# A recommendation tower on one core: the last phase with its first layer by chunk over four banks and its second by input block

### Which function is being tuned?

```python
e = jnp.stack([tbl_0[ids[:, 0]], ..., tbl_25[ids[:, 25]]], axis=1)
combined = jnp.concatenate([dense[:, None, :], e], axis=1)      # 2048 x 27 x 128
interactions = jnp.einsum('bfd,bgd->bfg', combined, combined)
z = jnp.concatenate([dense, interactions[:, TRIU_I, TRIU_J]], axis=1)   # 128 + 351
h = jnp.concatenate([z, dense], axis=1)
h = jnp.maximum(h @ W_top1 + b_top1, 0.0)    # 607 -> 512
h = jnp.maximum(h @ W_top2 + b_top2, 0.0)    # 512 -> 256
return h @ W_top3                            # 256 -> 1
```

### What was edited?

It touches the last phase only. The four writes of the last tile's products go two to SyncE's queue and two to ScalarE's, where they are issued before the split of the dense columns. The first layer runs input chunk by input chunk, the dense chunk first, over four output blocks in banks 0 to 3, and each block is released alone. ScalarE and VectorE empty blocks one by one. The second layer runs by input block into banks 4 and 5, and its two output blocks are emptied by ScalarE and by VectorE. The store's four pieces go two to each of the same two queues.

```diff
@@ -84,6 +84,7 @@
 
 
 FIRST_LAYER_BANK, H2_BANK, Y_BANK, PRODUCT_BANK = 0, 0, 1, 2
+LAST_H2_BANK = 4
 
 
 def quarters_done(T, q):
@@ -251,19 +252,24 @@
 
             return ps[:, 2 * k + x // 2, NS * (x % 2):NS * (x % 2) + NS]
 
-        def h1_half(m):
+        def h1_half(n, m):
+
+            if n == PHASES - 1:
+                return ps[:, FIRST_LAYER_BANK + m, 0:NS]
             return ps[:, FIRST_LAYER_BANK + m // 2, NS * (m % 2):NS * (m % 2) + NS]
 
-        def h2_half(m):
+        def h2_half(n, m):
+            if n == PHASES - 1:
+                return ps[:, LAST_H2_BANK + m, 0:NS]
             return ps[:, H2_BANK, NS * m:NS * m + NS]
 
         block = ctx.enter_context(nc.Block())
 
-        def write_products(engine, T):
+        def write_products(engine, T, ps=range(4)):
 
             engine.wait_ge(s_prod[V], 2 * (T + 1))
             engine.wait_ge(s_prod[S], 2 * (T + 1))
-            for p in range(4):
+            for p in ps:
                 engine.dma_start(z[T // TP, 4 * (T % TP) + p].rearrange("r c g -> r (c g)"),
                                  prod[64 * (p // 2) + p % 2:64 * (p // 2) + M:2, p % 2].rearrange("r c g -> r (c g)")).then_inc(s_z, 16)
 
@@ -330,7 +336,7 @@
                 if n + 1 < PHASES:
                     load_wide(sp, n + 1)
                 for T in range(TP * n, TP * n + TP):
-                    write_products(sp, T)
+                    write_products(sp, T, range(2) if T == TILES - 1 else range(4))
                     if T + RING < TILES:
                         load_dense(T + RING)
                 if n + 1 < PHASES:
@@ -341,7 +347,7 @@
                     read_pairs(sp, n, 1)
             sp.wait_ge(s_y, PHASES)
             to = out.rearrange("(g p t) o -> p g (t o)", p=4, t=TILES)
-            for p in range(4):
+            for p in range(2):
                 sp.dma_start(to[p], y_all[GT * p:GT * p + GT, :]).then_inc(s_out, 16)
             sp.wait_ge(s_out, 64)
 
@@ -453,24 +459,48 @@
                     if n == 0:
                         pe.wait_ge(s_lo, PIECES)
                 for m in ms:
-                    layer(h1_half(m), w1[:, :, 0, m, :], dense_t[:], True, False)
+                    layer(h1_half(n, m), w1[:, :, 0, m, :], dense_t[:], True, False)
                     for k in range(3):
                         if m == 0:
                             pe.wait_ge(s_pairs_lo, 3 * n + k + 1)
-                        last = layer(h1_half(m), w1[0:K1[k], :, k + 1, m, :], pairs_t[0:K1[k], :, k, :], False, k == 2)
+                        last = layer(h1_half(n, m), w1[0:K1[k], :, k + 1, m, :], pairs_t[0:K1[k], :, k, :], False, k == 2)
                     if m % 2:
                         last.then_inc(s_h1_ps, 1)
+
+            def last_layers():
+
+                n = PHASES - 1
+                pe.wait_ge(s_picked, n * NK + NK)
+                pe.wait_ge(s_dense_lo, n + 1)
+                for m in range(M1):
+                    if m >= PRODUCT_BANK:
+                        q = m - PRODUCT_BANK
+                        pe.wait_ge(s_prod[q % 2 == 0], quarters_done(TILES - 1, q))
+                    layer(h1_half(n, m), w1[:, :, 0, m, :], dense_t[:], True, False)
+                for k in range(3):
+                    pe.wait_ge(s_pairs_lo, 3 * n + k + 1)
+                    for m in range(M1):
+                        last = layer(h1_half(n, m), w1[0:K1[k], :, k + 1, m, :], pairs_t[0:K1[k], :, k, :], False, k == 2)
+                        if k == 2:
+                            last.then_inc(s_h1_ps, 1)
+                for k in range(M1):
+                    pe.wait_ge(s_h1_lo, n * M1 + k + 1)
+                    for m in range(M2):
+                        last = layer(h2_half(n, m), w2[:, :, k, m, :], h1[:, :, k, :], k == 0, k == M1 - 1)
+                        if k == M1 - 1:
+                            last.then_inc(s_h2_ps, 1)
+                third_layer(n)
 
             def second_layer(n, mk):
                 for m, k in mk:
                     if m == 0 and k % 2 == 0:
                         pe.wait_ge(s_h1_lo, n * M1 + k + 2)
-                    last = layer(h2_half(m), w2[:, :, k, m, :], h1[:, :, k, :], k == 0, k == M1 - 1)
+                    last = layer(h2_half(n, m), w2[:, :, k, m, :], h1[:, :, k, :], k == 0, k == M1 - 1)
                 if mk[-1] == LAYER2[-1]:
                     last.then_inc(s_h2_ps, 1)
 
             def third_layer(n):
-                pe.wait_ge(s_h2, n + 1)
+                pe.wait_ge(s_h2, n + 1 + (n == PHASES - 1))
                 for t in range(TP):
                     for k in range(M2):
                         last = nc.tensor.matmul(ps[:, Y_BANK, t:t + 1], h2[:, k, t * P:(t + 1) * P], w3[:, k:k + 1],
@@ -516,9 +546,7 @@
                     third_layer(n - 1)
                 multiply(T1, 2)
                 multiply(T1, 3)
-            first_layer(PHASES - 1, range(M1))
-            second_layer(PHASES - 1, LAYER2)
-            third_layer(PHASES - 1)
+            last_layers()
 
         @block.vector
         def _(dve):
@@ -559,8 +587,8 @@
                                             pairs_t[rows, HI, k, :].bitcast(F32), ALU.subtract).then_inc(s_pairs_lo, 1)
 
             def low_h1(n, m):
-                dve.wait_ge(s_h1_hi, n * M1 + m // 2 * 2 + 2)
-                nc.vector.scalar_tensor_tensor(h1[:, LO, m, :], h1_half(m), 0.0, h1[:, HI, m, :].bitcast(F32),
+                dve.wait_ge(s_h1_hi, n * M1 + (m + 1 if n == PHASES - 1 else m // 2 * 2 + 2))
+                nc.vector.scalar_tensor_tensor(h1[:, LO, m, :], h1_half(n, m), 0.0, h1[:, HI, m, :].bitcast(F32),
                                                ALU.max, ALU.subtract).then_inc(s_h1_lo, 1)
 
             def low_dense(n):
@@ -641,6 +669,8 @@
             low_pairs(PHASES - 1)
             for m in range(M1):
                 low_h1(PHASES - 1, m)
+            dve.wait_ge(s_h2_ps, PHASES + 1)
+            nc.vector.tensor_scalar(h2[:, 1, :], h2_half(PHASES - 1, 1), b2[:, 1:2], 0.0, ALU.add, ALU.max).then_inc(s_h2, 1)
             empty_results(PHASES - 1)
 
         @block.scalar
@@ -675,15 +705,16 @@
                     copy(pairs_t[rows, HI, k, :], pairs_f[rows, k, :]).then_inc(s_pairs_hi, 1)
 
             def high_h1(n, m):
-                act.wait_ge(s_h1_ps, n * M1 // 2 + m // 2 + 1)
-                nc.scalar.activation(h1[:, HI, m, :], h1_half(m), ACT.Relu).then_inc(s_h1_hi, 1)
+                act.wait_ge(s_h1_ps, n * M1 // 2 + (m if n == PHASES - 1 else m // 2) + 1)
+                nc.scalar.activation(h1[:, HI, m, :], h1_half(n, m), ACT.Relu).then_inc(s_h1_hi, 1)
 
             def rectify_h2(n):
                 if n == 0:
                     act.wait_ge(s_small, 32)
                 act.wait_ge(s_h2_ps, n + 1)
-                for m in range(M2):
-                    last = nc.scalar.activation(h2[:, m, :], h2_half(m), ACT.Relu, bias=b2[:, m:m + 1])
+
+                for m in range(1 if n == PHASES - 1 else M2):
+                    last = nc.scalar.activation(h2[:, m, :], h2_half(n, m), ACT.Relu, bias=b2[:, m:m + 1])
                 last.then_inc(s_h2, 1)
 
             def high_dense(n):
@@ -751,12 +782,18 @@
                     rectify_h2(n - 1)
                 empty_products(act, copy, S, T1, 0)
                 empty_products(act, copy, S, T1, 2)
+                if n == PHASES - 1:
+                    write_products(act, T1, range(2, 4))
                 high_dense(n)
             read_pairs(act, PHASES - 1, 2)
             high_pairs(PHASES - 1)
             for m in range(M1):
                 high_h1(PHASES - 1, m)
             rectify_h2(PHASES - 1)
+            act.wait_ge(s_y, PHASES)
+            to = out.rearrange("(g p t) o -> p g (t o)", p=4, t=TILES)
+            for p in range(2, 4):
+                act.dma_start(to[p], y_all[GT * p:GT * p + GT, :]).then_inc(s_out, 16)
 
 
 # ---- launch: one core; inputs and outputs as the reference has them ----
```

### What did one profiled run look like?

One profiled execution on the slowest core, in us unless ns is written; L12 is line 12 of the kernel. 1 busy time (PEld: TensorE's weight loads), 2 busy tenths in 40 slices (PEclk: granted clock), 3 DMA queues, 4 the chain that ended last, 5 costly groups with the idle time before them and its releaser, 6 DMA issues.

```text
span 400.2 us, 10136 instructions
## 1 busy us (share of the span) xinstructions
PE 336.2 (84%) x4266; PEld 327.0 (82%) x4266; DVE 216.0 (54%) x374; ACT 109.6 (27%) x216; POOL 279.0 (70%) x263
## 2 busy tenths in 40 slices
PE   3386589998999789999999599989999599999074
PEld 2386579998999789998999599988999599999064
DVE  2789649835684337835683347635783347633110
ACT  4541532223212321223222222233122231233011
POOL 5878777777777777777777778777877777770000
PEclk9999869999999989999999989999999989999668
DMA  8964353342334133333334223332333323211200
GB/s 232 261 164 120 101 178 116 84 125 67 93 95 121 55 94 93 75 117 94 91 74 123 70 73 103 83 104 91 93 79 112 93 58 95 64 54 44 61 10 1
DMA packets 42051, 38.65 MB, mean 97 GB/s; under 512 B 31188, under 2 KB 33364, under 8 KB 42006
## 3 DMA queue, kind: packets, MB, share of 16 engines
q1 hardware_dynamic: 32535, 21.05, 19.0%
q0 software_dynamic: 8192, 16.79, 15.4%
q10 hardware_dynamic: 1279, 0.16, 0.3%
HBM read 32.39 MB, written 5.59 MB: 95 GB/s over the span
## 4 chain that ended last, share of the span: by engine, by line
POOL 69%; issue 20%; PE 5%; DMA 2%; SPq 2%; DVE 0%; ACT 0%; POOLq 0%; ACTq 0%
POOL arrived L363 69%; PE ps L445 3%; SPq L275 1%; PE ps L438 1%; DMA ids_all<-in_ids_dram 1%; DMA arrived<-in_tbl_dram,ids_all 1%; DMA z_scratch<-prod 1%; SPq L267 1%; PE ps_tr L423 1%; PE ps L476 1%; DMA pairs_f<-z_scratch 0%; POOLq L116 0%; DVE h L563 0%; ACT h L679 0%; DVE prod L244 0%
## 5 line engine op out<-in xcount | busy, mean ns | idle before, releaser
L363 POOL DMA_INDIRECT arrived<-in_tbl_dram,ids_all x256 | 278.2, 1087 | 79.9 <-issue 77.7
L405 PE MATMUL ps<-onehot,table 125*128 125x256 f32 x1280 | 158.6, 287 | 13.2 <-DVE table L551 8.8
L405 PEld LDWEIGHTS ps<-onehot,table 125*128 125x128 f32 x1280 | 156.6, 195 | 14.1 <-DVE table L551 13.7
L540 DVE TENSOR_SCALAR onehot<-ids_wide,vocab_f 125x768 fp32r<-125x768 f16 (+1 forms) x192 | 130.3, 679 | 27.4 <-PE ps L405 12.1
L438 PE MATMUL ps<-cols 128*52 128x52 f32 x2048 | 56.4, 217 | 5.7 <-issue 4.4
L438 PEld LDWEIGHTS ps<-cols 128*52 128x52 f32 x2048 | 53.7, 132 | 8.8 <-issue 5.9
L237 DVE COPY cols<-ps_tr 128x384 f32<-128x384 f32 (+1 forms) x40 | 24.5, 613 | 65.0 <-PE ps_tr L423 64.8
L423 PE MATMUL ps_tr<-ident,arrived 128*128 128x128 f32 x272 | 41.6, 292 | 18.1 <-DMA arrived<-in_tbl_dram,ids_all 12.8
L445 PE MATMUL ps<-pairs_t,w 120*128 120x256 f32 (+1 forms) x288 | 42.5, 294 | 16.0 <-DVE pairs_t L558 16.0
L445 PEld LDWEIGHTS ps<-pairs_t,w 120*128 120x128 f32 (+1 forms) x288 | 38.3, 199 | 17.9 <-DVE pairs_t L558 17.9
L423 PEld LDWEIGHTS ps_tr<-ident,arrived 128*128 128x128 f32 x272 | 33.0, 149 | 20.1 <-DMA arrived<-in_tbl_dram,ids_all 13.6
(11 more groups left out here) (43 smaller groups left out, 94.2 us busy)
## 6 DMA issues: line engine op xcount, KB each, us to landing
z_scratch<-prod SPq DMA_DIRECT2D x64, 84.5 KB
ids_wide<-ids_scratch SPq DMA_DIRECT2D x7, 640.0 KB, 4.0
arrived<-in_tbl_dram,ids_all POOLq DMA_INDIRECT x256
raw_a<-in_tbl_dram SPq DMA_DIRECT2D x4, 448.0 KB
arrived<-in_r_dense_features_dram SPq DMA_DIRECT2D x16, 64.0 KB, 2.6
raw_b<-in_tbl_dram SPq DMA_DIRECT2D x2, 448.0 KB
raw_d<-in_tbl_dram SPq DMA_DIRECT2D x2, 448.0 KB
arrived<-in_tbl_dram SPq DMA_DIRECT2D x2, 448.0 KB
```

The source lines that it names most:

```text
L363: pool.indirect_dma_start(arrived[:, T % RING, a, :], None, tables[f], bass.IndirectOffsetOnAxis(ids_all[:, T, f:f + 1], 0)).then_inc(s_ro ...
L405: last = nc.tensor.matmul(group_half(k, x), table[0:VP, FIRST_OF[k] + x, part, q * D:(q + 1) * D], onehot[0:VP, e % OH, x, :], start=(q == ...
L540: nc.vector.tensor_scalar(onehot[0:VP, e % OH, 0:count, :], ids_wide[0:VP, FIRST_OF[k]:FIRST_OF[k] + count, :], vocab_f[0:VP, q:q + 1], No ...
```

### How long did it take before?

| | before |
|---|---|
| time, median of 3 runs (lowest to highest) | 401.84 us (401.37 to 402.16) |
| time of the profiled execution | 401.99 us |
| its span in the profile | 400.2 us |
| TensorE matmul busy | 336.2 us (84%) |
| GpSimd busy | 279.0 us (70%) |
| VectorE busy | 216.0 us (54%) |
| ScalarE busy | 109.6 us (27%) |
| chain that ended last: GpSimd's gathers | 69% |

### Did it help?

Change in run time: -1.0%.

| | before | after |
|---|---|---|
| time, median of 7 runs each (lowest to highest) | 402.16 us (401.37 to 403.47) | 398.21 us (397.30 to 400.24) |
| ratio, 95% interval | | 0.9898 (0.9875 to 0.9922) |
| time and span of the profiled execution | 401.99, 400.2 us | 397.92, 396.1 us |

The change made the kernel 1.0% faster, 4.1 us on the 401.84 us of before, against 4.9 forecast; the time lies in the range.

A forecast was written before the change was run, and what follows sets the result against it. Behind the last product block one chain with no engine saturated sets the end: writes, reads, split, three layers, store. Gains 1.5 + 1.3 + 0.7 + 0.4 + 0.9 = 4.8, nearly 4.9 us, from 401.84 give 396.9 us, range 395.5 to 398.6.

The forecast's parts named there:

- Dense matmuls ahead of the pairs: First layer: all 12 dense matmuls run before the second pair chunk's split, about 30 of 42 remain; 12 fewer give 1.3 us.
- Half clock for about 4.6 us after the pairs: First layer: TensorE regains full clock some 4.6 us after the pairs arrive, as before; until then matmuls cost nearly twice 0.14 us.
- No stop between the layers: Second layer by input block: 24 matmuls run without the stop for emptying in pairs, 3.3 us against 3.9; 0.7 us gained.
- Emptying the second layer on two engines: Second layer's two output blocks, 0.84 us one behind the other on ScalarE, half overlap on two engines; 0.4 us gained.
- Stores on two queues: Final store: four issues take 1.73 us; two per queue gain 0.9 us.
- the writes: Last tile's four product writes to DRAM, two on each of two queues instead of four on one; 1.5 us gained.
- the last issue comes two slots earlier: Product writes: each takes 0.73 us of its queue, so two per queue bring the last issue 1.5 us forward.
- The strongest way to the other side: Tail: TensorE at half clock to the end, about 5 us, and writes gaining nothing on rate-sharing queues: 403 us; slower 0.04.

### Why the prediction held, and where its terms were off

The prediction was 396.9 us, 4.9 below before, in a range of 395.5 to 398.6. Measured were 398.21 us against 402.16 before, a ratio of 0.9898 or 4.1 us. The direction and the chain were right: behind the last product copy the end is set by writes, reads, split, three layers and store in a row.

**The main cause is the layers.** With their new order alone, writes and stores left on one queue, the kernel took 0.77% less (3.1 us); with the two queues alone 0.33% less (1.3 us); together 1.02%. In the traces of before and of the layers alone, both with the full clock 4.6 us behind the first pair matmul, the stretch from there to the third layer went from 12.9 to 10.2 us. That is 2.7 us, the larger part of the gain.

**Dense matmuls ahead of the pairs: 1.3 us forecast, 1.4 measured** from the first pair matmul to the first layer's end, 7.99 to 6.63 us. The forecast took twelve matmuls fewer behind the second chunk; at its own price of 0.14 us they would be 1.7 us, and it shows no working for 1.3, so that the figure came so close is in part luck. The trace before has 45 matmuls behind the first pair matmul, the one after 36; nine at 0.124 us, the step from start to start at full clock, are 1.1 us. The wait for the second chunk, now filled with the first chunk's other blocks, can be the rest: before, the fourth matmul was due at 383.53 us and started at 384.11, which is 2.7 matmuls at half clock, an estimated 0.3 us, less 0.1 because the clock returned 0.2 us later after the change. That the dense matmuls are the larger part is read from the traces. Putting nine of them back among the pairs gave 398.60 us, a ratio to before of 0.9903 against 0.9898, which cannot settle it.

**Half clock for about 4.6 us after the pairs: right in size, wrong as a constant.** After the change TensorE ran at 1.2 GHz (granted clock 0.50) until 4.8 us behind the first pair matmul, then at 2.4. That before and after agree so well is luck: in seven traces, one of each of seven kernels, it took 3.5 to 6.9 us. Keeping TensorE busy with matmuls that no one reads, so that the granted clock was 1.00 when the pairs came, brought the 60 matmuls of the first two layers from 9.65 to 7.58 us and the time from 398.2 to 396.4 us (from 0.9898 to 0.9826 of before). The Trainium skill, "TensorE: Matmul & The Clock Gate", Part 1, gives the start-to-start time as the columns over 1.2 GHz at the low level and over 2.4 GHz plus 2.5 ns at the high one; for 256 columns that makes, as estimates, 0.213 and 0.109 us. The first agrees with the 0.213 us measured; the second is too low here, where these matmuls, each with its own weights, took 0.124 us at full clock.

**No stop between the layers: 0.7 us forecast, 0.9 measured, by another mechanism.** The prediction credited the second layer's order by input block, and priced a matmul at 0.14 us where 0.124 is measured, which makes its 24 matmuls 0.3 us too long. With the second layer put back to output blocks and everything else as changed, the time was 398.07 us and the 24 matmuls had no gap. What is left to remove the stop is that the first layer's blocks are released and emptied one by one: the last one is split 0.9 us after the first layer's end and, in the order by output block, first needed after nine matmuls, 1.1 us. Before, the last two were released together and TensorE stood idle for 0.8 us. This is read from the timelines; a kernel with the blocks released in pairs again was not run.

**Emptying the second layer on two engines: 0.4 us forecast and measured** (0.93 to 0.57 us from its last matmul to the third layer). **Stores on two queues: 0.9 forecast, 0.7 measured** (3.16 to 2.43 us from the first issue to the end).

**The term that failed is the writes: 1.5 us forecast, 0.7 measured** from the last product copy to the first read. The step "the last issue comes two slots earlier" took an issue at 0.73 us on either queue. ScalarE's first write took 1.56 us and held back its second, which lands last. With all four writes on ScalarE and none on SyncE the first still took 1.37 us and the other three 0.77 each, so the two queues' meeting is not the main reason. Why ScalarE's first is slow stays open. A part may have come back elsewhere: in the kernel before, ScalarE's first read was its first issue of the tail and took 0.64 us against 0.37 after, and the time from the first read's issue to the first pair matmul became 0.2 us shorter, which was not forecast. The Trainium skill, "DMA: Bandwidth & Descriptors", section "Issuing engines are not separate DMA queues", says that starting transfers on several engines saves only the sequencer's time. The trace agrees: the last write takes 2.3 us from its issue to the landing both before and after, and only the issues ahead of it moved.

The strongest way to the other side, half clock to the end and no gain from the writes, did not come: the granted clock was 1.00 from 387 us to TensorE's last matmul at 393.4, and the writes did gain. Its first half occurs in part: with the two queues and the old layers the traced execution stayed at half clock for 6.9 us behind the first pair matmul.

The total came nearer than its parts: 0.8 us too much for the writes and 0.2 for the stores stand against 0.2 us too little between the layers and 0.2 in the reads. The five terms as they stand add up to 4.8 us, while 4.9 were taken off.

### What carries over to other kernels?

Where the tail of a kernel is a chain of short links, take out of it first what needs nothing of the last arrival (here the dense matmuls), and release accumulators one by one, so that emptying runs under the next matmuls; with that done, the order of the second layer's loops made no difference that these runs show. Price a DMA issue on the engine that will issue it: ScalarE's first write here cost twice that of SyncE. The wait ahead of the last matmuls was paid twice here, once as idle time and once as half clock; filling it with work that no one reads was worth another 0.7% here.

### What did the runs show of the hardware?

- The time from the first pair matmul to the full clock differed from trace to trace, with TensorE busy nearly throughout: 3.5, 4.6, 4.6, 4.8, 5.4, 6.1 and 6.9 us in seven traces, one of each of seven kernels with this tail. Four of them (4.6, 4.8, 5.4 and 6.1) run the same matmuls in the same order from the first pair matmul up to there; two traces of one and the same kernel were not taken. At 0.42 us lost for each microsecond, these 3.4 us are worth 1.4 us of time. That accounts for the 60 matmuls' 9.65 and 10.24 us in two kernels that have the same work there (4.8 and 6.1 us), and for the 6.79 and 7.75 us of 42 matmuls in two others (4.6 and 6.9 us).
- With the filling matmuls four runs lay within 0.8 us of each other, without them seven runs within 2.9 us. That the clock makes this spread fits the numbers above but was not tested by itself, and it is not the only candidate: the last product copy, ahead of the tail, ended between 371.1 and 372.6 us in the eight traces.
- ScalarE's first write of a burst took 1.56, 1.56, 1.57, 1.56 and 1.56 us in five traces beside SyncE's and 1.37 us alone; its next ones took 0.76 to 0.77 us, SyncE's 0.72 to 0.73.
- Two queues issued 15 reads each in 6.0 us, 0.33 and 0.35 us for a median read on SyncE and on ScalarE; SyncE alone had 0.33 us in the phase before. So ScalarE's reads did not slow SyncE's; ScalarE's reads alone were not measured.
